# First feed-forward row block interleaved with the last four tiles, attention's output stored by tile, keys and values projected ahead of the queries

## The chip, the cores and the metric

The kernel runs on all 8 cores of one Trainium2 chip, without any exchange between them: core 2b + r takes batch b, and of its 4096 positions the 2048 of parity r in blocks of 64. The metric is the device time of the slowest core in microseconds; a row of the profile is from core 1, the slowest in the profiled execution.

## The reference, cut to what matters

```
qkv = x @ qkv_w.T + qkv_b                    # x: 4 x 4096 x 1024, 16 heads of 64
att = softmax(causal(q @ k.T / 8)) @ v
x1  = layernorm(x + att @ out_w.T + out_b)
P   = x1 @ U1                                # rank 256
H   = gelu(P @ V1 + b1)                      # 4096 wide
y   = layernorm(x1 + (H @ U2) @ V2 + b2)
```

## The kernel before

A core owns 2048 query rows and computes keys and values of all 4096 rows of its batch. Products of weights and activations are made of bf16 halves: an operand is split into a high part (ScalarE copies float32 to bf16) and a low part (VectorE subtracts), and `mm3` (L745) adds three matmuls. A loaded float32 piece of 512 KB is split so by one ScalarE instruction (item `ha`, `act_split`, L1026) and one of VectorE (`lt`, L1112). Three staging buffers `stg` hold such pieces, and SyncE, which issues every DMA, loads piece n + 3 when piece n is split (L635, L706).

The order of all work is one list of items that `WorkOrder.build` writes. Every engine walks this list and executes its own share of each item in order, so an item that waits holds up all later items of the same engine. `mm` is a quarter of one 512-wide accumulation (6 matmuls; a tile is four such pieces, 24 matmuls); `ev`/`lo` evict a projection tile; `qk`, `p`, `s`, `pv` are one group of attention; `n1` to `n6` finish one unit (a pair of heads for 512 queries); `al`, `al2`, `res`, `ln`, `ln2`, `x1s`, `tr`, `th`, `tl` are output projection, residual, norm and transposition of one tile of 128 rows. Accumulations rotate through three PSUM banks (F0, F1, O1); a tile can start when the bank of the third last one was evicted (`pe_give`).

Activations come in chunks of 512 columns: each 1024 rows of the sequence have one chunk of own rows (`x_ownT`) and two of all rows (`x_fullT`). `project` (L168) walks three chunks n = 0, 1, 2: in before chunk 0 is the own one and gives four query tiles, chunks 1 and 2 give four key and four value tiles each. `bounds` and `bound` compute, from squares of queries and keys, the number that is subtracted in the exponent; `bnd` (L765) is its matmul and waits for the fourth tile's square (L1052). A split chunk is also stored to `xs_scr` (item `xs`, L639, 2 MB), to be read back for the second half of the heads. Two chunk buffers `xb` alternate.

The kernel begins with a prologue (`project(0, 0)` alone, with one piece split per step for the first 15 steps). Then eight stages of attention follow, each merged with the projection of the next; the last is merged with tiles 0 to 11 of the output projection. After it the list holds tiles 12 to 15 (`end` in `build`), with the 18 pieces of V1, U2 and V2 split on every second step. A tile's 16 heads are read from `ats_scr` by item `al` (L672, two DMAs of 128x8x128). After the list come the loops of the feed-forward part: `pe_ffn`, the loop at the end of `act`, and `dve_ffn` go through m = 0 to 127 (4 row blocks of 512 rows, 32 blocks of 128 hidden columns): `pe_h` makes hidden block m (6 matmuls into S), ScalarE applies gelu (L996), VectorE subtracts for the low half (L1274), `pe_u2` multiplies block m - 1 by U2 (6 matmuls), and the outputs of a row block (`pe_y`, `dve_y`) come during the next block.

Of the kernel before, what the change touches and what calls it, by code (L numbers as in the profile page):

```python
# [18 lines left out]
class WorkOrder:  # L19
# [49 lines left out]
    def put(self, *item):  # L69
# [6 lines left out]
        if item[0] == "st":  # L76
            k = self.proj_no[item[1:]]
            if k % 20 == 19 or item[1][0] == "q" and k % 20 == 3:
                self.stored.add((item[1][0] == "q", k // 20))
# [88 lines left out]
    def project(self, R, j):  # L168

        out = []  # L170
        chunks = [3 * (4 * R + j), 3 * (4 * R + j) + 1, 3 * (4 * R + j) + 2]
        for n, x in enumerate(chunks):
            kinds = "q" if n == 0 else "kv"
            for kind in kinds:
                for i in range(4):
# [5 lines left out]
                    if (kind, i, n) == ("k", 0, 1):  # L181
                        out.append(self.both(out.pop(), self.bounds(("bq", R, j, 0))))
# [8 lines left out]
            if (R, j) == (0, 3):  # L191

                if n == 0:
                    out.append(lambda: self.weights("q", 14))
# [151 lines left out]
    def build(self):  # L346
        order = [("x", 0, 0), ("q", 0, 0)] + [("x", 0, k) for k in (1, 2, 3)]
        order += [("q", 0, i) for i in (1, 2, 3)]
        order += [("k", 0, 0)] + [("x", 1, k) for k in range(4)] + [("k", 0, i) for i in (1, 2, 3)]
        order += [("v", 0, i) for i in range(4)]  # L350
# [3 lines left out]
        order += [("v1", 0), ("u2", 0), ("v1", 1), ("u2", 1), ("v2", 0), ("v2", 1)]  # L354
        order += [(w, k) for k in range(2, 8) for w in ("v1", "u2")]
# [32 lines left out]
        ws = [("v1", 0), ("u2", 0), ("v1", 1), ("u2", 1), ("v2", 0), ("v2", 1)]  # L388
        ws += [(w, k) for k in range(2, 8) for w in ("v1", "u2")]
# [14 lines left out]
class Program:  # L404
# [4 lines left out]
    def __init__(self):  # L409
# [29 lines left out]
        self.ats = scr("ats_scr", [4, 8, 128, 2, 512])  # L439
# [20 lines left out]
        self.wsum = al("wsum", [128, 2, 2, 512])  # L460
# [6 lines left out]
        self.atst = [al(f"atst{i}", [128, 2, 512], BF16) for i in range(2)]  # L467
# [123 lines left out]
    def split_io(self, n):  # L591
# [4 lines left out]
        if kind == "x":  # L596
            x, k = tag[1], tag[2]
            j, m = divmod(x, 3)
            src = self.d_xoT[:, 2 * k:2 * k + 2, 512 * j:512 * j + 512] if m == 0 else \
                self.d_xfT[:, 2 * k:2 * k + 2, 512 * (2 * j + m - 1):512 * (2 * j + m)]  # L600
# [23 lines left out]
    def sp(self, e):  # L624
# [7 lines left out]
        for it in w.items:  # L632
# [17 lines left out]
            elif kind == "ql":  # L650
# [3 lines left out]
                if p % 4 == 0:  # L654
                    self.sp_stored(e, 20 * (4 * R + g) + 4)
# [57 lines left out]
    def sp_store(self, e, key):  # L713
# [10 lines left out]
        elif kind == "k":  # L724
            e.dma_start(out=self.ks[4 * R + i, j, :, :, 512 * (n - 1):512 * n], in_=o).then_inc(sem, 16)
        else:
            t = 4 * (n - 1) + i
# [22 lines left out]
    def pe(self, e):  # L750
        w, s = self.w, self.s
        for it in w.items:
# [5 lines left out]
            elif kind == "pv":  # L758
                self.pe_pv(e, k)
            elif kind == "bnd":  # L760
# [39 lines left out]
    def pe_fill(self, e, key, k):  # L800
# [4 lines left out]
        if key[0] in ("q", "k", "v"):  # L805
            kind, R, j, n, i = key
            x = 3 * (4 * R + j) + n
            if key == ("q", 0, 0, 0, 0) and k == 0:
# [15 lines left out]
        elif key[0] == "o":  # L824
            ti, dk = key[1], key[2]
            if k == 0 and dk == 0:
                e.wait_ge(s["c_att"][ti % 2], 32 * (ti // 2 + 1))
# [86 lines left out]
    def pe_h(self, e, m):  # L914
        w, s = self.w, self.s
        tb, fc = divmod(m, 32)
# [483 lines left out]
```

## Time and profile before

| | us |
|---|---|
| runs shown | 2610.74, 2624.69, 2629.39; median 2624.69 |
| the profiled execution's own time | 2615.31 |
| its span on core 1 (the slowest) | 2613.7 |
| spans of the 8 cores | 2582.5 to 2613.7 |
| TensorE busy in the span | 2422.4 (93%) |
| VectorE, ScalarE, GpSimd busy | 1242.5, 1044.6, 114.7 |

The span is from the first to the last instruction on the core; 1.6 us of the execution's time lie around it. The granted clock is the share of TensorE's higher level (2.4 GHz) in a stretch; 0.50 is the lower one (1.2 GHz). A matmul's own time is modelled and overlaps the next one's, so the distance of two starts is read and not the length.

### The profile page before, as it was taken

What the parts mean: (1) busy time and instruction counts of PE and PEld (TensorE: products, weight loads), DVE (VectorE), ACT (ScalarE), POOL (GpSimd) and SP (SyncE); (2) the same over time, 40 slices, a digit from 0 to 9 for tenths busy, and PEclk for the clock granted to TensorE, in tenths of its full rate; (3) what the DMA queues carried; (4) which work ended last, traced back from release to release, by engine and by line L of the source; (5) the groups of instructions that cost most, each with busy time, mean ns of one, the idle gap of its engine ahead of it and who ended that gap; (6) DMA issues with size and microseconds to landing.
All of it is one profiled execution on the core that took longest, in us unless ns stands there. A gap on an engine that the chain in (4) does not pass through costs nothing.

```text
span 2613.7 us, 37446 instructions; the slowest of 8 cores (2582.5 to 2613.7 us)
## 1 busy us (share of the span) xinstructions
PE 2422.4 (93%) x13800; PEld 959.9 (37%) x13800; DVE 1242.5 (48%) x1197; ACT 1044.6 (40%) x1294; POOL 114.7 (4%) x108
## 2 busy tenths in 40 slices
PE   5799999999998999899999999799999878999996
PEld 2344433433332333344334333233333333444432
DVE  3324365465555555333444555466566462243343
ACT  3334354454545555333543555344444231222211
POOL 0000000000000000000000000001011011010111
PEclk8899999999999999999999999899999989999998
DMA  7765563264334231323522422253321161010011
GB/s 208 201 200 156 155 226 127 67 218 126 120 111 153 90 105 41 131 91 112 191 101 69 162 86 85 80 166 106 89 85 53 45 201 49 1 65 32 33 65 49
DMA packets 181968, 290.91 MB, mean 111 GB/s; under 512 B 42912, under 2 KB 121888, under 8 KB 178720
## 3 DMA queue, kind: packets, MB, share of 16 engines
q1 hardware_dynamic: 181792, 288.52, 34.5%
q8 instruction: 115, 1.88, 0.3%
q14 instruction: 61, 0.50, 0.1%
HBM read 196.21 MB, written 92.27 MB: 110 GB/s over the span
## 4 chain that ended last, share of the span: by engine, by line
PE 80%; DMA 8%; DVE 3%; issue 3%; ACT 2%; POOL 1%; SPq 1%; DVEq 0%; ACTq 0%; POOLq 0%
PE O L890 18%; PE S L864 13%; PE F L746 9%; PE F L748 8%; PE F L747 8%; PE O L746 5%; PE O L748 5%; PE O L747 5%; PE S L746 3%; PE S L748 3%; PE S L747 3%; DMA stg<-x_fullT 2%; DMA arA<-x_scr 2%; DMA stg<-qkv_wT 2%; DMA vs_scr<-arA 1%
## 5 line engine op out<-in xcount | busy, mean ns | idle before, releaser
L1085 ACT ACTIVATE arB<-S,mneg 128x1024 f32<-128x1024 f32 (+6 forms) x640 | 586.1, 964 | 650.6 <-PE S L864 352.3
L890 PE MATMUL O<-arB 128*64 128x512 f32 (+7 forms) x2560 | 530.3, 535 | 17.0 <-ACT t L973 17.0
L1203 DVE TENSOR_TENSOR wsum<-wsum,arB 128x2048 f32<-128x2048 f32 x168 | 386.9, 2303 | 279.7 <-ACT arB L1085 279.1
L746 PE MATMUL F<-arA 128*128 128x512 bf16 x1080 | 420.3, 389 | 62.9 <-DMA arA<-ats_scr 23.9
L864 PE MATMUL S<-arB 64*128 64x512 bf16 (+7 forms) x3840 | 407.2, 342 | 24.0 <-ACT arB L1085 14.8
L747 PE MATMUL F<-arA 128*128 128x512 bf16 x1080 | 417.3, 386 | 0.0
L748 PE MATMUL F<-arA 128*128 128x512 bf16 x1080 | 417.2, 386 | 0.0
L864 PEld LDWEIGHTS S<-arB 64*128 64x128 bf16 x3840 | 149.0, 94 | 355.3 <-issue 251.6
L1203 DVE TENSOR_TENSOR tot<-tot,arB 128x512 f32<-128x512 f32 (+7 forms) x248 | 184.1, 742 | 178.7 <-ACT arB L1085 164.3
L890 PEld LDWEIGHTS O<-arB 128*64 128x64 f32 x2560 | 154.5, 137 | 292.6 <-issue 287.8
L746 PE MATMUL O<-arA 128*128 128x512 bf16 x520 | 201.1, 387 | 22.3 <-DVE arA L1168 10.2
L996 ACT ACTIVATE arA<-S,b 128x512 f32<-128x512 f32 x128 | 87.9, 687 | 291.6 <-PE S L748 287.7
L747 PE MATMUL O<-arA 128*128 128x512 bf16 x520 | 200.0, 385 | 0.0
L748 PE MATMUL O<-arA 128*128 128x512 bf16 x520 | 199.4, 383 | 0.0
L746 PEld LDWEIGHTS F<-arA 128*128 128x128 bf16 x1080 | 106.6, 99 | 237.7 <-issue 137.5
L1274 DVE TENSOR_TENSOR arA<-arA 128x512 bf16<-128x512 f32 x128 | 91.8, 719 | 209.5 <-ACT arA L996 197.5
L1112 DVE TENSOR_TENSOR arA<-stg,arA 128x1024 bf16<-128x1024 f32 x82 | 101.1, 1246 | 170.8 <-ACT arA L1026 170.8
L748 PEld LDWEIGHTS F<-arA 128*128 128x128 bf16 x1080 | 107.3, 99 | 133.5 <-issue 10.4
L746 PE MATMUL S<-arA,arB 128*128 128x512 bf16 x384 | 146.4, 381 | 6.2 <-DVE arA L1274 4.4
L748 PE MATMUL S<-arA,arB 128*128 128x512 bf16 x384 | 146.5, 382 | 0.0
L747 PEld LDWEIGHTS F<-arA 128*128 128x128 bf16 x1080 | 107.3, 99 | 105.2 <-issue 7.7
L747 PE MATMUL S<-arA,arB 128*128 128x512 bf16 x384 | 145.1, 378 | 0.0
(105 smaller groups left out, 1734.6 us busy)
## 6 DMA issues: line engine op xcount, KB each, us to landing
arB<-ks_scr SPq DMA_DIRECT2D x80, 512.0 KB, 4.3
arB<-vs_scr SPq DMA_DIRECT2D x80, 512.0 KB, 5.4
xs_scr<-arA SPq DMA_DIRECT2D x12, 2048.0 KB, 12.5
arA<-xs_scr SPq DMA_DIRECT2D x12, 2048.0 KB, 9.7
stg<-x_fullT SPq DMA_DIRECT2D x32, 512.0 KB, 5.8
ks_scr<-arA SPq DMA_DIRECT2D x64, 256.0 KB, 3.0
vs_scr<-arA SPq DMA_DIRECT2D x64, 256.0 KB, 3.3
stg<-qkv_wT SPq DMA_DIRECT2D x24, 512.0 KB, 5.4
```

Source lines behind the costliest of these rows:

```text
L746: e.matmul(out, lh, rh, start=start, stop=False)
L747: e.matmul(out, lh, rl, start=False, stop=False)
L748: return e.matmul(out, ll, rh, start=False, stop=stop)
L864: last = e.matmul(self.S[par][:, h, q0:512], kt[hp, a], qt[hp, b, q0:512], start=(a + b == 0), stop=(a == 1 and d < 0))
L890: last = e.matmul(self.O[0][64 * h:64 * h + 64, q0:512], vt[:, 64 * h:64 * h + 64], p[:, h, q0:512], start=(cc == 0), stop=(cc == 8 * g + 7))
L996: e.activation(out=self.h32[m % 4], in_=self.S[0][:, m % 2], func=AF.Gelu_apprx_tanh, bias=self.b1[:, fc:fc + 1], scale=1.0).then_inc(s["a ...
L1085: e.activation(out=self.p32[G % 2][:, par, :, q0:512], in_=self.S[par][:, :, q0:512], func=AF.Exp, bias=self.mneg[:, u:u + 1], scale=0.125 ...
L1112: e.tensor_tensor(lo, st, hi, ALU.subtract).then_inc(s["v_ls"], 1)
L1203: e.tensor_tensor(out, a, b, ALU.add).then_inc(self.s["v_sum"], 1)
L1274: e.tensor_tensor(self.hl[m % 4], self.h32[m % 4], self.hh[m % 4], ALU.subtract).then_inc(s["v_hl"], 1)
```

## The change

Three edits.

**Keys and values first.** Chunk 0 of `project` is now of all rows and gives keys and values; chunk 1 is the own one and gives the queries; chunk 2 is as before. The first twenty pieces to be split stand in the same order of need. Addresses (`split_io`, the stores of keys and values, the columns of `kst`), the count at which queries are known to be stored (12 for 4) and the place of the weights of the second half's queries follow from it.

**Attention's output in memory by tile.** `ats_scr` is laid out by tile of 128 rows, so a unit's store writes 4 pieces of 512 bytes to each partition's place and a tile is read by one DMA of 4 KB for each partition; it was two DMAs of 256-byte pieces.

**First row block among the last tiles.** The steps m = 0 to 31 of the feed-forward part stand in the list, as items `h` and `u2`, from the eighth step of tile 12 on: `h` m, then about two steps of the tiles, then `u2` m - 1, and a piece of weights is split on every second m. The loops after the list begin at m = 32. To be free by then, the hidden blocks use the memory of `wsum` and `totl`.

```
@@ project
-            kinds = "q" if n == 0 else "kv"
+            kinds = "q" if n == 1 else "kv"
@@ build
-        order = [("x", 0, 0), ("q", 0, 0)] + [("x", 0, k) for k in (1, 2, 3)]
-        order += [("q", 0, i) for i in (1, 2, 3)]
-        order += [("k", 0, 0)] + [("x", 1, k) for k in range(4)] + [("k", 0, i) for i in (1, 2, 3)]
-        order += [("v", 0, i) for i in range(4)]
+        order = [("x", 0, 0), ("k", 0, 0)] + [("x", 0, k) for k in (1, 2, 3)]
+        order += [("k", 0, i) for i in (1, 2, 3)] + [("v", 0, i) for i in range(4)]
+        order += [("q", 0, 0)] + [("x", 1, k) for k in range(4)] + [("q", 0, i) for i in (1, 2, 3)]
...
-        for n, f in enumerate(end):
-            if ws and n % 2 == 0:
+        for n, f in enumerate(end[:8]):
+            if n % 2 == 0:
                 self.do_split(self.ls_no[ws.pop(0)])
             f()
             self.step()
-        for t in ws:
-            self.do_split(self.ls_no[t])
-            self.step()
+        rest = end[8:]
+        done = 0
+        for m in range(32):
+            self.put("h", m)
+            if m % 2 == 0 and ws:
+                self.do_split(self.ls_no[ws.pop(0)])
+            upto = len(rest) * (m + 1) // 32
+            for f in rest[done:upto]:
+                f()
+                self.step()
+            done = upto
+            if m > 0:
+                self.put("u2", m - 1)
         self.flush()
@@ Program.__init__
-        self.ats = scr("ats_scr", [4, 8, 128, 2, 512])
+        self.ats = scr("ats_scr", [4, 4, 128, 8, 2, 128])
...
-        self.h32 = [cut(A, 16 + 2 * i, 2).bitcast(F32) for i in range(4)]
-        self.hh = [cut(A, 16 + 2 * i, 2).rearrange("p (t two) -> p t two", two=2)[:, :, 1] for i in range(4)]
-        self.hl = [cut(A, 24 + i, 1) for i in range(4)]
+
+        self.h32 = [cut(wsumb, 2 * i, 2).bitcast(F32) for i in range(4)]
+        self.hh = [cut(wsumb, 2 * i, 2).rearrange("p (t two) -> p t two", two=2)[:, :, 1] for i in range(4)]
+        self.hl = [self.totl[i // 2][:, i % 2] for i in range(4)]
@@ sp
-                e.dma_start(out=self.ats[g, p], in_=self.atst[k % 2]).then_inc(s["c_at"][k % 2], 16)
+                e.dma_start(out=self.ats[g, :, :, p].rearrange("c p h t -> p c (h t)"),
+                            in_=self.atst[k % 2].rearrange("p c h t -> p c (h t)")).then_inc(s["c_at"][k % 2], 16)
...
-                src = self.ats[g, :, :, :, 128 * c:128 * c + 128].rearrange("a p h t -> p a h t")
-                for h in range(2):
-                    e.dma_start(out=self.att[k % 2][:, :, h], in_=src[:, :, h]).then_inc(s["c_att"][k % 2], 16)
+                e.dma_start(out=self.att[k % 2], in_=self.ats[g, c]).then_inc(s["c_att"][k % 2], 16)
@@ pe_ffn
-        for m in range(128):
+        for m in range(32, 128):
             self.pe_h(e, m)
-            if m > 0:
-                self.pe_u2(e, m - 1)
-            if m >= 32 and 4 <= m % 32 < 12:
+            self.pe_u2(e, m - 1)
+            if 4 <= m % 32 < 12:
@@ act
+            elif kind == "h":
+                self.act_gelu(e, k)
```

On SyncE's queue in the prologue, after the first 2 MB store of a split chunk, there stood before (`stg<-qkv_wT` and `stg<-x...` are pieces to be split, `xs_scr<-arA` is the store of a chunk, `qs_scr` and `ks_scr` take finished queries and keys; each waits for the split of the piece three ahead of it):

```order
L639 DMA xs_scr<-arA 128x8192 [waits v_ls]
L706 DMA stg<-qkv_wT 128x8x128 [waits v_ls]
L706 DMA stg<-x_fullT 128x2x512 [waits v_ls] x4
L706 DMA stg<-qkv_wT 128x8x128 [waits v_ls]
L723 DMA qs_scr<-arA 128x1024 [waits v_bank]
L706 DMA stg<-qkv_wT 128x8x128 [waits v_ls] x2
L639 DMA xs_scr<-arA 128x8192 [waits v_ls]
L706 DMA stg<-qkv_wT 128x8x128 [waits v_ls] x2
L723 DMA qs_scr<-arA 128x1024 [waits v_bank]
L706 DMA stg<-qkv_wT 128x8x128 [waits v_ls] x2
```

and now, from the same store on:

```order
L649 DMA xs_scr<-arA 128x8192 [waits v_ls]
L715 DMA stg<-qkv_wT 128x8x128 [waits v_ls] x5
L715 DMA stg<-x_ownT 128x2x512 [waits v_ls]
L734 DMA ks_scr<-arA 256x1x512 [waits v_bank]
L715 DMA stg<-x_ownT 128x2x512 [waits v_ls] x3
L715 DMA stg<-qkv_wT 128x8x128 [waits v_ls]
L734 DMA ks_scr<-arA 256x1x512 [waits v_bank]
L715 DMA stg<-qkv_wT 128x8x128 [waits v_ls] x2
L649 DMA xs_scr<-arA 128x8192 [waits v_ls]
```

The second store of a chunk stood ahead of the last four pieces of the prologue (two, then two more, of `qkv_wT`); it now stands behind the last of them.

On SyncE at the start of the last stage, where the first tile of the output projection is read (`ats_scr` is attention's output, `out_wT` its weights, `ks_scr` and `vs_scr` keys and values), there stood before:

```order
L741 DMA arB<-ks_scr 128x2048 [waits t_pv]
L742 DMA arB<-vs_scr 128x1024
L672 DMA arA<-ats_scr 128x8x128 [waits t_bank,c_at0,c_at1]
L672 DMA arA<-ats_scr 128x8x128
L706 DMA stg<-out_wT 128x1024 [waits v_ls] x3
```

and now:

```order
L750 DMA arB<-ks_scr 128x2048 [waits t_pv]
L751 DMA arB<-vs_scr 128x1024
L681 DMA arA<-ats_scr 128x2048 [waits t_bank,c_at0,c_at1]
L715 DMA stg<-out_wT 128x1024 [waits v_ls] x3
L687 DMA arA<-x_own 128x1024 [waits c_st0,c_st1,c_st2,c_st3]
```

One DMA stands where two stood, and the pieces of `out_wT` behind it move up by one issue.

On ScalarE after the second piece of U2 (`arB<-stg` splits weights, `arA<-F` and `arA<-O` of 128x4x128 are transposed rows, `wsum<-S` is gelu), there stood before:

```order
L1026 ACTIVATE arB<-stg1 128x4x256 [waits c_stg1]
L1026 ACTIVATE arB<-stg2 128x1024 [waits c_stg2]
L1026 ACTIVATE arB<-stg0 128x1024 [waits c_stg0]
L985 ACTIVATE arA<-F0 128x4x128 [waits t_bank]
L1026 ACTIVATE arB<-stg1 128x2x512 [waits c_stg1]
L985 ACTIVATE arA<-F1 128x4x128 [waits t_bank]
L1026 ACTIVATE arB<-stg2 128x4x256 [waits c_stg2]
L1026 ACTIVATE arB<-stg0 128x2x512 [waits c_stg0]
```

and now:

```order
L1046 ACTIVATE arB<-stg1 128x4x256 [waits c_stg1]
L1019 ACTIVATE wsum<-S0,b1 128x512 [waits t_h,v_sum]
L1046 ACTIVATE arB<-stg2 128x2x512 [waits c_stg2]
L1019 ACTIVATE wsum<-S0,b1 128x512 [waits t_h] x2
L1046 ACTIVATE arB<-stg0 128x4x256 [waits c_stg0]
L1001 ACTIVATE arA<-F0 128x4x128 [waits t_bank]
L1001 ACTIVATE arA<-F1 128x4x128 [waits t_bank]
L1019 ACTIVATE wsum<-S0,b1 128x512 [waits t_h]
L1019 ACTIVATE wsum<-S0,b1 128x512 [waits t_h,t_u2,v_hl]
L1046 ACTIVATE arB<-stg1 128x2x512 [waits c_stg1]
```

The gelus of the first row block stood behind the whole list; now they stand between the splits and the evictions of the tiles.

## Rows read from the trace of the kernel before

**Rows 1.** The page's first part: busy us (share of the span) xinstructions.
```profile
PE 2422.4 (93%) x13800; PEld 959.9 (37%) x13800; DVE 1242.5 (48%) x1197; ACT 1044.6 (40%) x1294; POOL 114.7 (4%) x108
```

**Rows 2.** Windows: busy PE, PEld, DVE, ACT, POOL; granted clock; DMA share; GB/s.
```profile
0.00:65.00 65.00, 34.89 (x120) 13.40 (x120) 21.39 (x27) 20.16 (x21) 0.19 (x4) 0.89 0.75 208
...
2200.00:2300.00 100.00, 100.00 (x459) 44.19 (x457) 29.46 (x45) 26.31 (x39) 0.82 (x2) 1.00 0.00 1
```

**Rows 3.** Timeline of PE, prologue: start, us, what [idle before <-releaser].
```profile
78.31 0.62 PE L765 MATMUL O<-arA,ones 128*32 128x512 bf16 x4 [15.04 <-ACT arA L1052]
```

**Rows 4.** Chain that ended last, 40 to 80 us: start, us, what.
```profile
47.13 5.61 DMA stg<-qkv_wT
...
55.28 13.90 DMA stg<-qkv_wT
...
71.72 4.16 DMA stg<-qkv_wT
```

**Rows 5.** Timeline of SyncE's queue, prologue: the second store of a chunk.
```profile
53.03 0.53 SPq L639 DMA_DIRECT2D xs_scr<-arA  x1
```

**Rows 6.** DMA issues of the run: count, KB each, median us from issue to landing.
```profile
arB<-ks_scr SPq DMA_DIRECT2D x80, 512.0 KB, 4.3
...
xs_scr<-arA SPq DMA_DIRECT2D x12, 2048.0 KB, 12.5
...
arA<-ats_scr SPq DMA_DIRECT2D x32, 256.0 KB, 5.6
```

**Rows 7.** Timeline, SyncE's queue and PE, start of the last stage.
```profile
1688.86 2.48 SPq L672 DMA_DIRECT2D arA<-ats_scr  x2
...
1697.70 0.59 PE L746 MATMUL F<-arA 128*128 128x512 bf16 x1 [13.74 <-DMA arA<-ats_scr]
...
1701.71 0.58 PE L746 MATMUL F<-arA 128*128 128x512 bf16 x1 [1.28 <-DVE arA L1112]
```

**Rows 8.** Timeline, SyncE's queue and PE, the read for tile 12.
```profile
2092.99 1.36 SPq L672 DMA_DIRECT2D arA<-ats_scr  x2
...
2098.92 0.59 PE L746 MATMUL F<-arA 128*128 128x512 bf16 x1 [10.16 <-DMA arA<-ats_scr]
```

**Rows 9.** Window from tile 12's first matmul to the gelu of m = 32.
```profile
2098.92:2276.22 177.30, 158.88 (x714) 71.72 (x715) 66.45 (x85) 46.60 (x62) 17.62 (x14) 0.94 0.28 84
```

**Rows 10.** Timeline of PE: a tile's first matmul, transposes after its last, the next tile.
```profile
2070.98 0.38 PE L746 MATMUL F<-arA 128*128 128x512 bf16 x1
...
2076.16 0.60 PE L786 MATMUL F<-ident,arA 128*128 128x128 f32 x4
...
2077.37 0.38 PE L746 MATMUL F<-arA 128*128 128x512 bf16 x1 [0.18 <-issue]
```

**Rows 11.** Timeline of ScalarE: gelus of m = 32 and 33, and a copy.
```profile
2276.22 0.69 ACT L996 ACTIVATE arA<-S,b 128x512 f32<-128x512 f32 x1 [1.94 <-PE S L748]
2278.85 0.69 ACT L996 ACTIVATE arA<-S,b 128x512 f32<-128x512 f32 x1 [1.94 <-PE S L748]
2279.44 1.08 ACT L1008 ACTIVATE arA<-S 128x512 bf16<-128x512 f32 x2
```

**Rows 12.** Waits of PE from 2098 to 2277 us: us in total, times, longest.
```profile
PE O L746 <- DVE arA L1168: 7.2, 1, 7.2
PE F L786 <- DVE arA L1163: 3.8, 1, 3.8
```

**Rows 13.** Timeline of VectorE: start and end of one tile's norm.
```profile
2112.73 0.69 DVE L1175 BATCH_NORM_STATS2 bns<-arA 128x6 f32<-128x512 f32 x1
...
2115.53 0.81 DVE L1163 TENSOR_SCALAR arA<-arA,mv 128x1024 f32<-128x1024 f32 x1 [1.21 <-POOL mv L1350]
```

**Rows 14.** The page's costliest groups: the low half of a hidden block.
```profile
L1274 DVE TENSOR_TENSOR arA<-arA 128x512 bf16<-128x512 f32 x128 | 91.8, 719 | 209.5 <-ACT arA L996 197.5
```

**Rows 15.** Lines of ScalarE: the only load of a table at the gelus.
```profile
L996 ACT ACT_TABLE_LOAD x1 | 1.3, 1283 | 2.6 <-PE S L748 2.6
```

**Rows 16.** Waits of PE from 2300 to 2345 us, where outputs come beside hidden blocks.
```profile
PE O L746 <- DVE arA L1274: 3.0, 4, 1.3
```

More of the change, by code:

```diff
@@ L77, in put @@
             k = self.proj_no[item[1:]]
-            if k % 20 == 19 or item[1][0] == "q" and k % 20 == 3:
+            if k % 20 == 19 or item[1][0] == "q" and k % 20 == 11:
                 self.stored.add((item[1][0] == "q", k // 20))
@@ L180, in project @@
                     self.chunk_last[x] = key
-                    if (kind, i, n) == ("k", 0, 1):
-                        out.append(self.both(out.pop(), self.bounds(("bq", R, j, 0))))
+                    if (kind, i, n) == ("k", 0, 2):
+                        out.append(self.both(out.pop(), self.bounds(("bq", R, j, 1))))
                     elif (kind, i) == ("v", 0):
@@ L353, in build @@
         order += [("wo", i) for i in range(8)] + [("u1", i) for i in range(2)]
-        order += [("v1", 0), ("u2", 0), ("v1", 1), ("u2", 1), ("v2", 0), ("v2", 1)]
-        order += [(w, k) for k in range(2, 8) for w in ("v1", "u2")]
+        ws = [(w, k) for k in range(8) for w in ("v1", "u2")] + [("v2", 0), ("v2", 1)]
+        order += ws
         self.ls = [(t, None) for t in order]
@@ L459, in __init__ @@
         self.rowb = al("rowb", [128, 1024])
-        self.wsum = al("wsum", [128, 2, 2, 512])
+        wsumb = al("wsum", [128, 4096], BF16)
+        self.wsum = wsumb.bitcast(F32).rearrange("p (s h q) -> p s h q", s=2, h=2)
         self.totb = [al(f"tot{i}", [128, 2048], BF16) for i in range(2)]
@@ L466, in __init__ @@
         self.t32 = al("t32", [128, 512])
-        self.atst = [al(f"atst{i}", [128, 2, 512], BF16) for i in range(2)]
+        self.t4 = self.t32.rearrange("p (c t) -> p c t", c=4)
+        self.atst = [al(f"atst{i}", [128, 4, 2, 128], BF16) for i in range(2)]
         self.arA = al("arA", [128, 92 * KB], BF16)
@@ L759, in pe @@
                 self.pe_pv(e, k)
+            elif kind == "h":
+                self.pe_h(e, k)
+            elif kind == "u2":
+                self.pe_u2(e, k)
             elif kind == "bnd":
@@ L807, in pe_fill @@
             x = 3 * (4 * R + j) + n
-            if key == ("q", 0, 0, 0, 0) and k == 0:
+            if key == ("k", 0, 0, 0, 0) and k == 0:
                 e.wait_ge(s["c_const"], 64)
@@ L916, in pe_h @@
         tb, fc = divmod(m, 32)
+        if m == 0:
+            e.wait_ge(s["a_exp"], 2 * len(w.groups))
         if tb == 0 and fc % 4 == 0:
@@ L966, in act @@
                 self.act_ev(e, k)
+            elif kind == "h":
+                self.act_gelu(e, k)
             elif kind == "qk":
@@ L987, in act, with act_gelu @@
                              bias=0.0, scale=1.0).then_inc(s["a_th"], 1)
-        for m in range(128):
-            tb, fc = divmod(m, 32)
-            e.wait_ge(s["t_h"], m + 1)
-            if m == 0:
-                e.wait_ge(s["t_bank"], w.n_banks)
-            if m >= 4:
-                e.wait_ge(s["t_u2"], m - 3)
-                e.wait_ge(s["v_hl"], m - 3)
-            e.activation(out=self.h32[m % 4], in_=self.S[0][:, m % 2], func=AF.Gelu_apprx_tanh,
-                         bias=self.b1[:, fc:fc + 1], scale=1.0).then_inc(s["a_g"], 1)
-            if tb > 0 and fc == 1:
-                self.act_q2(e, tb - 1)
-        self.act_q2(e, 3)
+        for m in range(32, 128):
+            self.act_gelu(e, m)
+            if m % 32 == 1:
+                self.act_q2(e, m // 32 - 1)
+        self.act_q2(e, 3)
+    def act_gelu(self, e, m):
+        w, s = self.w, self.s
+        fc = m % 32
+        e.wait_ge(s["t_h"], m + 1)
+        if m == 0:
+            e.wait_ge(s["v_sum"], w.sums[-1])
+        if m >= 4:
+            e.wait_ge(s["t_u2"], m - 3)
+            e.wait_ge(s["v_hl"], m - 3)
+        e.activation(out=self.h32[m % 4], in_=self.S[0][:, m % 2], func=AF.Gelu_apprx_tanh,
+                     bias=self.b1[:, fc:fc + 1], scale=1.0).then_inc(s["a_g"], 1)
     def act_q2(self, e, tb):
@@ L1114, in dve @@
                 self.dve_lo(e, k)
+            elif kind == "h":
+                self.dve_h(e, k)
             elif kind == "n3":
@@ L1268, in dve_ffn @@
         s = self.s
-        for m in range(128):
+        for m in range(32, 128):
             tb, fc = divmod(m, 32)
-            e.wait_ge(s["a_g"], m + 1)
-            if m >= 4:
-                e.wait_ge(s["t_u2"], m - 3)
-            e.tensor_tensor(self.hl[m % 4], self.h32[m % 4], self.hh[m % 4], ALU.subtract).then_inc(s["v_hl"], 1)
-            if tb > 0 and fc == 2:
+            self.dve_h(e, m)
+            if fc == 2:
                 self.dve_q2(e, tb - 1)
-            if tb > 0 and 5 <= fc < 15:
+            if 5 <= fc < 15:
                 self.dve_y(e, 8 * (tb - 1), fc - 5)
@@ L1281, in dve_ffn, with dve_h @@
             self.dve_y(e, 24, k)
+    def dve_h(self, e, m):
+        s = self.s
+        e.wait_ge(s["a_g"], m + 1)
+        if m == 0:
+            e.wait_ge(s["t_bank"], self.tno[31])
+        if m >= 4:
+            e.wait_ge(s["t_u2"], m - 3)
+        e.tensor_tensor(self.hl[m % 4], self.h32[m % 4], self.hh[m % 4], ALU.subtract).then_inc(s["v_hl"], 1)
     def dve_q2(self, e, tb):
```

24 lines of the change are left out of this document (11 added, 13 removed).

## The prediction

> **What bounds the kernel.** I read the page's shares first, then windows, then TensorE's waits by line and in order of time, and the chain of waits only inside the stretches that the edits touch. TensorE is busy for 2422 of 2613.7 us, every other engine for less than half [rows 1]. So the end moves only where TensorE stands still or runs at its lower clock level. In the dense part it does neither: 100.0 busy of 100 us at a granted clock of 1.00 [rows 2]. The lost time lies in a few places, and the edits go to three of them: the prologue (34.9 busy of the first 65 us [rows 2]), the two reads of attention's output that TensorE waits for [rows 7, 8], and the stretch from tile 12 to the end of the first feed-forward row block [rows 9].
>
> **Keys and values first.** The reader would expect a gain because eight tiles instead of four can run on the first chunk. The rows say otherwise. TensorE's longest wait there is 15.04 us, for an eviction on ScalarE (L1052) [rows 3], not for data: ScalarE takes splits and evictions in the order of the list, and the fourth tile's eviction stands behind the split of the twentieth piece. The edit leaves that position as it is, since both lists split one piece per step. What differs is what is ahead of the last pieces on the DMA queue. In the chain, the seventeenth piece took 13.90 us where the fourteenth took 5.61 [rows 4], and 2.25 us ahead of it a 2 MB store of a chunk was issued [rows 5], of a kind that takes 12.5 us [rows 6]. The changed queue puts this store behind the twentieth piece. So the seventeenth should take about 5.61, and the twentieth, which took 4.16 us after the store had cleared [rows 4], about 5.61 as well: 13.90 + 4.16 - 2 x 5.61 = 6.84. The wait of 15.04 becomes about 8.2, and everything behind it moves up by **6.8 us**, since the 15 tiles that are left follow each other without a wait. Bounds: 0, if what follows on the queue takes the store's place, and 13.90 - 5.61 = 8.3, if only the seventeenth piece changes. I take 6.8, whose two durations are rows of the same chain. The store itself then runs beside pieces that are needed some 40 us later. All stages after the prologue keep their instructions' places; only the kind of the tiles in them changes, so I count nothing there (a rival below does).
>
> **Attention's output by tile.** Where the last stage begins, two DMAs are issued in 2.48 us and TensorE starts 8.84 us after the first issue [rows 7]. One DMA of 4 KB per partition has its nearest row in the load of keys, 512 KB in 4.3 us [rows 6]: half the issue and 4.3 make 5.5, 3.3 less. But the second quarter of that tile waits for a weight piece [rows 7], which moves up only by the issue saved, 1.2, and by what the lighter read leaves of the queue. Between 1.2 and 3.3 I take **2.5**; the floor is 0. At tile 12 the wait ended 5.93 us after the issue [rows 8]; 0.37 of issue, as for other single DMAs, or half of 1.36 = 0.68, and 4.3 make 4.7 to 5.0, so **1.0** less, between 0 and 1.6. The other reads are hidden behind attention. The stores, now in 512-byte pieces, are not shown in any row; between the last one and the read for tile 12 three tiles of 5.18 us [rows 10] stand in the list, so I price them at nothing, and some microseconds more for each would still be hidden.
>
> The Trainium skill (DMA: Bandwidth & Descriptors, "Why small descriptors are slow (HBM only)") counts for a 256-byte piece 8 cycles of data and 3 of overhead. By it a read of 5.6 us would shrink to an estimated 4.1 and each of these two terms would be 0.2 larger; rows 6 have 4.3 for the nearest load, and the sum goes by that.
>
> **First row block among the last tiles.** From tile 12's first matmul to the gelu of m = 32 before took 177.3 us, of which 158.9 were busy [rows 9]. The work in it at full clock: 12 tiles (8 of output projection, 4 of `u`) at 2076.16 - 2070.98 = 5.18 us [rows 10] are 62.2; 32 steps of `h` and `u2` at 2278.85 - 2276.22 = 2.63 us [rows 11] are 84.2; five pairs of transposes at 2077.37 - 0.18 - 2076.16 = 1.03 [rows 10] are 5.2. That is 151.6, so 25.7 us are lost: 18.4 idle, and 7.3 at the lower clock level behind the idle gaps, of which there were three large ones (10.2 [rows 8], 7.2 and 3.8 with what follows it [rows 12]). With `h` and `u2` between the tiles the waits for residuals, norms and reads get cover. What stays: a slow start behind the wait of tile 12, a third of 7.3, 2.4. Then two places where the chain on VectorE is longer than its new cover. After tile 12: gelu 0.69 [rows 11], low half 0.72 [rows 14], norm 3.6 (2112.73 to 2116.34 [rows 13]) and three subtractions of some 0.7, 7.1 in all, against a pair of transposes and four half steps of 1.31 on TensorE, 6.3: 0.8. At tile 15: two half steps, 0.69, 0.72 and 3.6, 7.6, against the same 6.3: 1.3. Another 1.2 for what the rows don't show. The gain is 25.7 - 5.7 = **20.0 us**, between 8 (each of the 31 `u2` waits 0.4 more) and 23.3 (only the slow start stays).
>
> ScalarE has 46.6 busy in these 177 us and VectorE 66.5 [rows 9], so neither becomes the bound on average. Queued behind a gelu that waits are the splits and the transposes' copies, behind a low half on VectorE the residuals and norms.
>
> A rule that speaks against mixing gelu into this list: the Trainium skill (ScalarE: Activation LUTs, "Table sets: the hidden batching unit") has functions grouped by table set, since each change of set is a load. Here one load stands for all 128 gelus [rows 15] though copies come between them [rows 11]; the same section says that cheap functions such as copy lie in every set, which agrees. As a mechanism: two loads of 1.28 us [rows 15] for each of 32 steps would be 82 us, and the time 2615.3 - 30.3 + 82 = 2667. I give it 1 in 100.
>
> **The sum.** 6.8 + 2.5 + 1.0 + 20.0 = 30.3. Against the profiled execution's own 2615.3 that is 2585.0, 1.16% less. The median of the runs shown is 2624.7, 0.36% above that execution, so a median of the changed kernel is forecast at 2585.0 x 1.0036 = 2594.3.
>
> **The rivals** (times against 2615.3, in brackets on the scale of the median).
> - The prologue keeps its wait: the store was not the cause, or the pieces of `qkv_wT`, now five in a row, take as long. For it speaks that the positions on ScalarE are the same; against it 13.90 beside 5.61. Sum 23.5, 2591.8 (2601).
> - Half of the tail's gain: `h` and `u2` come in order with res, norms and splits, and each wait on VectorE now holds TensorE too. Gain 10, sum 20.3, 2595.0 (2604).
> - The third chunk comes late. Its pieces could be split after the fourth tile and now only after the eighth, with four tiles of cover instead of eight. Against it: the first chunk of the next projection had just four tiles of cover before, and TensorE never waited there for a split piece. At 2 us for each of seven projections, 14 are given back: 2599.0 (2608).
> - Slower: in the interleaved block every `u2` waits for its low half (L1274), as happens where outputs share VectorE with hidden blocks: 4 waits in 45 us, the longest 1.3 [rows 16]. At 1.3 for each of 31 steps, 40.3 us, the time is 2625.3 (2635). It decides from 1.0 us per step on (30.3 / 31). Against it: there each step has 2.6 us of TensorE work, here about 4.7, so the cover is larger.
>
> **How the numbers follow.** The forecast has 0.55, the prologue's rival 0.18, half the tail 0.15, the late chunk 0.06, slower 0.05, table loads 0.01. A measurement of this kernel can tell about 1% from no change, 26 us here. The forecast lies beyond that by 4 us; with its terms' bounds I take 0.8 of it as faster by over 1%, and a third of the prologue's rival and a fifth of the tail's: 0.44 + 0.06 + 0.03, about 0.53. Slower by over 1% holds only the table loads and the far end of the slower rival: 0.03. Within 1%: 0.44. The best bounds together are 8.3 + 3.3 + 1.6 + 23.3 = 36.5, 2579 against the profiled execution; the range begins there at 2579 and reaches to 2614, past the late chunk on the scale of the median.
>
> **What would show it.** In the changed trace TensorE's wait at the first `bnd` should be about 8 us, the seventeenth piece land in some 6 us, and the prologue's last tile end about 7 us earlier. The first matmul of the output projection should come 5 to 7 us after its read is issued. From tile 12's first matmul to the gelu of m = 32 should take about 157 us with a granted clock near 1.00 and waits of 1 to 2 us at the first `u` tile and the last transposes, none regularly at `u2`. The forecast is wrong if that stretch takes over 165 us, if the wait at the first `bnd` stays at 15, or if a wait for the split of a third chunk appears within a stage.

## The result, and the profile after

The changed kernel takes 2604.3 us (median of 12 runs) beside 2624.8 us of the kernel before in the same job. The ratio is 0.9941, 95% interval [0.9912, 0.9969]: 0.6% faster, some 15 us, where 1.16% and 30 us were forecast. In some executions of every kernel the cores of one die or both show a lower granted clock and take longer; all ratios and intervals leave these out, the two medians do not, and in the job of the first four runs below one die was in that state in every execution. The profiled execution took 2601.42 us; its slowest core, 5, has a span of 2599.8 us. Means over the eight cores of the two profiled executions show where the time went (a unit's eviction is ScalarE's copy of its output out of PSUM, `t<-O`, L973, now L989):

| | forecast us | measured us |
|---|---|---|
| start of the prologue's first `bnd`: 77.6, now 70.3 | -6.8 | -7.3 |
| stage 0, between the second and third unit's eviction (35.3, now 44.2) | 0 | +8.9 |
| stage 4, the same two units (35.3, now 39.3) | 0 | +4.0 |
| wait for the first read of attention's output: 13.95, now 12.52 | -2.5 | -1.4 |
| wait for the read of tile 12: 9.85, now 8.95 | -1.0 | -0.9 |
| last unit's eviction to the gelu of m = 32: 222.6, now 207.5 | -21.0 | -15.1 |
| mean of the spans: 2597.2, now 2585.9 | -30.3 | -11.3 |

(The next to last row holds tile 12's read; forecast 20.0 + 1.0. Without counting that read twice the rows above the last add up to -10.9.)

The prologue did what was forecast. On core 5, TensorE's wait at the first `bnd`, the page's chain of waits and SP's queue:

```profile
69.75 0.62 PE L778 MATMUL O<-arA,ones 128*32 128x512 bf16 x4 [7.92 <-ACT arA L1072]
```
```profile
53.93 4.67 DMA stg<-x_ownT
...
61.15 6.17 DMA stg<-qkv_wT
```
```profile
61.60 0.76 SPq L649 DMA_DIRECT2D xs_scr<-arA  x1
```

The seventeenth piece takes 4.67 us and the twentieth 6.17, together 10.84 where 18.06 stood [rows 4] and 11.2 were forecast; the wait of [rows 3] is 7.92 us, and the 2 MB store of [rows 5] is now issued behind the twentieth piece. The loss lies in the stages, which were priced at nothing. Core 5, windows (columns: stretch, its length, busy us and instructions of PE, PEld, DVE, ACT, POOL, granted clock, DMA share, GB/s):

```profile
200.00:300.00 100.00, 93.66 (x587) 40.85 (x587) 45.02 (x50) 42.35 (x60) 1.24 (x1) 0.95 0.40 130
```

Before, core 1 had no idle time in the same window:

```profile
200.00:300.00 100.00, 100.00 (x647) 44.28 (x645) 46.86 (x53) 42.83 (x61) 1.24 (x1) 1.00 0.47 148
```

The timeline of core 5 at the idle stretch in it, stage 0, PE, then ScalarE, then VectorE:

```profile
246.92 0.40 PE L778 MATMUL F<-arA,ones 128*32 128x512 bf16 x4
...
253.66 0.58 PE L755 MATMUL O<-arA 128*128 128x512 bf16 x1 [6.34 <-DVE arA L1218]
```
```profile
244.14 2.00 ACT L1046 ACTIVATE arA<-stg 128x1024 bf16<-128x1024 f32 x2
248.50 1.06 ACT L1046 ACTIVATE arA<-stg 128x1024 bf16<-128x1024 f32 x1 [2.37 <-DMA stg<-x_fullT]
249.47 0.70 ACT L996 ACTIVATE atst<-t,qkvb 128x512 bf16<-128x512 f32 x1
250.08 0.67 ACT L1069 ACTIVATE arA<-O,qkvb 128x512 bf16<-128x512 f32 x1
```
```profile
244.04 3.35 DVE L1141 RECIPROCAL s<-F 128x512 f32<-128x512 f32 x1
247.49 0.69 DVE L1144 TENSOR_TENSOR t<-t,s 128x512 f32<-128x512 f32 x1
248.10 1.22 DVE L1132 TENSOR_TENSOR arA<-stg,arA 128x1024 bf16<-128x1024 f32 x1
249.24 0.68 DVE L1161 TENSOR_REDUCE kst<-F 128x1 f32<-128x512 f32 x1
249.84 2.35 DVE L1132 TENSOR_TENSOR arA<-stg,arA 128x1024 bf16<-128x1024 f32 x2
252.10 0.74 DVE L1156 SCALAR_TENSOR_TENSOR atst<-t,qkvb,atst 128x512 bf16<-128x512 f32 x1
252.77 0.74 DVE L1218 SCALAR_TENSOR_TENSOR arA<-O,qkvb,arA 128x512 bf16<-128x512 f32 x1
```

TensorE has issued the bound of the queries (L778) and wants the next key tile's bank. That bank is freed by the eviction of the tile before, L1069 on ScalarE and L1218 on VectorE. On ScalarE it stands behind three splits, one of which waits for its DMA, and behind the unit's norm (L996). VectorE ends the wait: it has no idle time in these rows, and L1218 stands there behind the reciprocal of 3.35 us, the splits' low halves (L1132) and the norm's low half (L1156). The matmuls that follow the gap run at the lower clock level, 0.63 us each where 0.38 is usual (granted clock 0.50 from 253.66 to 258.86). Stage 4 has the same wait on the same pair, without splits; there the norm itself waits for the reciprocal:

```profile
1183.88 0.72 ACT L996 ACTIVATE atst<-t,qkvb 128x512 bf16<-128x512 f32 x1 [2.95 <-DVE t L1144]
1184.51 0.67 ACT L1069 ACTIVATE arA<-F,qkvb 128x512 bf16<-128x512 f32 x1
```
```profile
1186.75 0.38 PE L755 MATMUL F<-arA 128*128 128x512 bf16 x1 [2.75 <-DVE arA L1218]
```

The start of the last stage, SP's queue and then PE, answers to [rows 7]:

```profile
1690.26 0.36 SPq L737 DMA_DIRECT2D vs_scr<-arA  x1
1694.55 0.33 SPq L750 DMA_DIRECT2D arB<-ks_scr  x1
...
1696.49 0.43 SPq L681 DMA_DIRECT2D arA<-ats_scr  x1
```
```profile
1703.98 0.58 PE L755 MATMUL F<-arA 128*128 128x512 bf16 x1 [13.63 <-DMA arA<-ats_scr]
```

Of the wait of 13.63 us, 7.5 follow the issue of the read. The other 6.1 lie ahead of it: SP waits for the store of values, issued at 1690.26, to land before it issues the loads of keys and values, and the read stands behind those. At tile 12 it is alike; there SP waits to issue the second of two stores of finished rows (L690), and the read stands behind it:

```profile
2085.70 11.89 SPq L690 DMA_DIRECT2D x_scr<-arA  x2
2097.78 0.32 SPq L681 DMA_DIRECT2D arA<-ats_scr  x1
```
```profile
2103.77 0.58 PE L755 MATMUL F<-arA 128*128 128x512 bf16 x1 [10.22 <-DMA arA<-ats_scr]
2132.33 0.38 PE L755 MATMUL O<-arA 128*128 128x512 bf16 x1 [3.78 <-DVE arA L1190]
2237.97 0.63 PE L799 MATMUL F<-ident,arA 128*128 128x128 f32 x4 [1.93 <-DVE arA L1185]
2266.34 0.38 PE L755 MATMUL S<-arA,arB 128*128 128x512 bf16 x1 [0.41 <-DVE arA L1208]
```

The last three of these are all of TensorE's waits over 0.4 us in the interleaved stretch, whose window (columns as above) answers to [rows 9]:

```profile
2103.77:2268.00 164.23, 158.03 (x714) 71.25 (x715) 68.78 (x85) 44.60 (x62) 19.22 (x14) 0.96 0.27 90
```

### The profile page after: what moved, and what is told of

Read it like the earlier page. It is cut to its first block, busy times and chain, and to the rows that moved or that the text cites. A ratio compares the mean times of both kernels' runs of the same rounds, so it can differ in the third digit from the quotient of the medians.

```text
span 2599.8 us, 37432 instructions; the slowest of 8 cores (2565.9 to 2599.8 us)
## 1 busy us (share of the span) xinstructions
PE 2423.3 (93%) x13800; PEld 959.1 (37%) x13800; DVE 1241.2 (48%) x1197; ACT 1040.5 (40%) x1294; POOL 117.1 (5%) x108
## 2 busy tenths in 40 slices
DMA packets 163280, 290.91 MB, mean 112 GB/s; under 512 B 9888, under 2 KB 105248, under 8 KB 160032
## 4 chain that ended last, share of the span: by engine, by line
PE 81%; DMA 8%; DVE 3%; issue 3%; ACT 3%; POOL 1%; SPq 1%; ACTq 0%; DVEq 0%; POOLq 0%
PE O L903 19%; PE S L877 13%; PE F L755 9%; PE F L756 8%; PE F L757 8%; PE O L755 5%; PE O L757 5%; PE O L756 5%; PE S L755 3%; PE S L757 3%; PE S L756 3%; DMA stg<-x_ownT 2%; DMA arA<-x_scr 2%; DMA stg<-qkv_wT 2%; DMA vs_scr<-arA 1%
## 5 line engine op out<-in xcount | busy, mean ns | idle before, releaser
L877 PE MATMUL S<-arB 64*128 64x512 bf16 (+7 forms) x3840 | 409.8, 344 | 20.9 <-ACT arB L1105 15.2
L1019 ACT ACTIVATE wsum<-S,b 128x512 f32<-128x512 f32 x128 | 87.9, 687 | 331.5 <-PE S L757 331.5
L1309 DVE TENSOR_TENSOR totl<-wsum 128x512 bf16<-128x512 f32 x128 | 91.8, 718 | 223.9 <-ACT wsum L1019 208.9
L1132 DVE TENSOR_TENSOR arA<-stg,arA 128x1024 bf16<-128x1024 f32 x82 | 101.0, 1245 | 168.4 <-ACT arA L1046 168.3
L1218 DVE SCALAR_TENSOR_TENSOR arA<-F,qkvb,arA 128x512 bf16<-128x512 f32 x65 | 48.6, 748 | 150.2 <-ACT arA L1072 149.9
L1046 ACT ACTIVATE arA<-stg 128x1024 bf16<-128x1024 f32 x82 | 85.3, 1056 | 81.5 <-DMA stg<-qkv_wT 29.3
L755 PE MATMUL S<-arA,arB 128*128 128x512 bf16 x256 | 97.1, 379 | 0.4 <-DVE arA L1208 0.4
```

The costliest lines, as they stand in the source:

```text
L755: e.matmul(out, lh, rh, start=start, stop=False)
L877: last = e.matmul(self.S[par][:, h, q0:512], kt[hp, a], qt[hp, b, q0:512], start=(a + b == 0), stop=(a == 1 and d < 0))
L1019: e.activation(out=self.h32[m % 4], in_=self.S[0][:, m % 2], func=AF.Gelu_apprx_tanh, bias=self.b1[:, fc:fc + 1], scale=1.0).then_inc(s["a ...
L1046: e.activation(out=hi, in_=st, func=AF.Copy, bias=0.0, scale=1.0).then_inc(s["a_ls"], 1)
L1132: e.tensor_tensor(lo, st, hi, ALU.subtract).then_inc(s["v_ls"], 1)
L1218: e.scalar_tensor_tensor(o[:, 1], bank, self.qkvb[:, c:c + 1], o[:, 0], ALU.add, ALU.subtract).then_inc(s["v_bank"], 1)
```

## The experiments

Ratios are to the kernel before in the same job. The first runs of keys and values first, of keys first in the first query block, of attention's output and of the interleaved block give waits of cores 4 to 7 alone; all but attention's output have a second run, which gives the ratio.

**Keys and values first alone.** The hunks that set the order of the tiles (`kinds = "q" if n == 1 else "kv"` and what follows from it) applied to the kernel before.

> The kernel before with keys and values first and nothing else of the change. Theory A (the prologue's gain is given back in the stages): the first wait for an eviction in the prologue falls from about 14 us to 7 to 10, but the third chunk of a projection, whose pieces are now split under four tiles instead of eight, comes late: a wait of about 6 us in stage 0 and one of about 3 us in stage 4 that the kernel before does not have. Net 0 to 8 us slower than before. Rival B (these two waits come from the other two parts of the change, or from the moved store): no such waits here, and the kernel is about 7 us faster than before.

> Keys and values first alone, a second time. Theory A: not faster than the kernel before, 0 to 8 us slower, since the waits of 6.3 us in stage 0 and 2.8 us in stage 4, with the slower matmuls behind them, give back the prologue's 7. Rival B (the prologue's gain reaches the end): 5 to 7 us faster.

Measured: ratio 1.0025 [1.0004, 1.0045], 1 to 12 us slower. Mean waits: 9.1 at the first `bnd`, 6.34 in stage 0, 2.76 in stage 4. Core 0 of the second run:

```profile
71.38 0.62 PE L764 MATMUL O<-arA,ones 128*32 128x512 bf16 x4 [9.87 <-ACT arA L1051]
...
253.27 0.58 PE L745 MATMUL O<-arA 128*128 128x512 bf16 x1 [6.34 <-DVE arA L1195]
...
1165.07 0.38 PE L745 MATMUL F<-arA 128*128 128x512 bf16 x1 [2.75 <-DVE arA L1195]
```

The two waits belong to this part, and they cost more than its gain. Rival B falls.

**The 2 MB store moved, the order kept.**

```
-            if tag[0] == "x" and tag[2] == 3:
+            if tag[0] == "x" and tag[2] == 3 and tag[1] != 1:
                 self.after(1, "xs", tag[1])
+            if item[1] == 19:
+                self.after(1, "xs", 1)
```

> The kernel before, its order of tiles unchanged, with one edit: the 2 MB store of the second chunk stands on SP's queue behind the issue of the twentieth piece. Theory A (this store, and not the order of the tiles, makes the prologue's wait): the first wait for an eviction falls from about 14 us to 7 to 10, as in the changed kernel, no wait of 6 us in stage 0 and none of 3 us in stage 4; 6 to 8 us faster than the kernel before. Rival B (eight tiles on the first chunk are what covers the pieces): the wait stays at 13 us or more.

Measured: 0.9977 [0.9965, 0.9989], 3 to 9 us faster; the mean wait at the first `bnd` falls from 15.2 to 9.3, and no wait appears in stages 0 and 4. The store's place alone gives most of the prologue's gain: the first `bnd` starts 5.2 us earlier in the mean, 7.3 in the changed kernel. Theory A holds.

**Keys first in the first query block only.** `own` is the chunk that the queries read.

```
-            kinds = "q" if n == 1 else "kv"
+            own = 1 if j == 0 else 0
+            kinds = "q" if n == own else "kv"
...
```

> The changed kernel with keys and values first only in the projections of the first query block (the prologue and its counterpart for the second half of the heads); the other projections take the queries first, as before the change. Theory A (the loss in stages 0 and 4 comes from the third chunk's late pieces): the waits of 6.3 us in stage 0 and 2.8 us in stage 4 vanish, the prologue's gain stays, 8 to 13 us faster than the changed kernel, 23 to 28 us faster than the kernel before. Rival B (the loss belongs to the store or the queue, not to the order of the tiles): the wait in stage 0 stays and the time is that of the changed kernel.

> Keys first only in the first query block, with the other two parts, a second time. Theory A: 22 to 28 us faster than the kernel before; the two reads listed earlier are each worth 4 to 7 us beyond it. Rival B: 16 us, as the changed kernel.

Measured: 0.9934 [0.9908, 0.9959], 17 us (11 to 24) faster than before. The waits in stages 0 and 4 are gone on all cores and the wait at the first `bnd` stays at 8.7. The time is under the 22 to 28 expected and its interval overlaps that of the changed kernel, so what it gains over that kernel is shown by the waits (and by the two stretches between evictions, 35.3 us each as before) and not settled by the time.

**Attention's output by tile alone.** The hunks on `ats`, `atst`, `n4` to `n6` and `al`.

> The kernel before with attention's output stored by tile and read with one transfer, nothing else. Theory A (the read stands behind other work on SP's queue, so its own length matters little): the wait at the start of the last stage falls by 1 to 2 us and that for tile 12 by about 1, 2 to 3 us in all, not separable from no change. Rival B (the 256-byte pieces were what the wait consisted of): both waits fall to half, 10 us or more in all.

Measured, waits of cores 4 to 7 alone: 12.6 at the last stage's start and 8.9 for tile 12, where cores 4 to 7 had 13.7 and 9.9 in the profile of the kernel before. That is theory A's 1 to 2 us and 1 us; rival B falls. The time gives no verdict.

**The interleaved row block alone.** The hunks on `build`'s tail, `h32`, `hl`, `pe_ffn`, `act_gelu` and `dve_h`.

> The kernel before with the first row block interleaved among the last four tiles, nothing else. Theory A (this part carries the whole measured gain): 13 to 16 us faster than before. Rival B (the parts need each other, since the read for tile 14 stands in the interleaved stretch): under 10 us.

> The interleaved row block alone, a second time. Theory A: 13 to 16 us faster than the kernel before, as measured from the last attention unit to the gelu of m = 32 in the changed kernel. Rival B: under 10.

Measured: 0.9965 [0.9940, 0.9990], 9 us (3 to 16) faster. In its trace the stretch from the last unit's eviction to the gelu of m = 32 is 207.6 us in the mean, 15.0 less than before and as much as in the changed kernel, which is theory A's 13 to 16; the time's interval holds both theories.

**The two reads listed earlier**, on top of keys first in the first query block; one run for each and one for both.

```
-            if dk == 0 and ti not in (11, 15):
+            if dk == 0 and ti != 15:
                 out.append(lambda: self.put("al", ti + 1))
...
+        if item[0] == "st" and self.proj_no[item[1:]] == 159:
+            self.items.append(("al", 0))
...
+            if (u, b) == (28, 3) and self.lt_put < self.ls_no[("wo", 2)] + 1:
+                break
```

> The kernel with keys first only in the first query block, and attention's read for tile 12 listed among tile 11's matmuls, ahead of the store of tile 11's rows. Theory A (the read waits behind the two stores of finished rows on SP, not for its data): it is issued about 11 us earlier, TensorE's wait of 8 to 10 us for it vanishes, 9 to 12 us faster than the same kernel without this edit. Rival B (the read waits for the last attention output or for its buffer): the wait stays within 2 us of what it was.

> The kernel with keys first only in the first query block, and at the start of the last stage attention's first read and the next three weight pieces listed ahead of the last store of values and the two loads of keys and values that wait for it. Theory A (the read stands on SP behind loads that wait for a store to land): TensorE's wait of 12 to 13.6 us falls to 5 to 7, the following waits for weight pieces stay under 4 us in all, 4 to 8 us faster than the same kernel without this edit. Rival B (the weight pieces set the start whatever the read does): what the read gives is taken by the wait for the second weight piece, under 2 us faster.

> Keys first only in the first query block, with both reads listed earlier. Theory A (the places are independent): the gains add, 14 to 19 us faster than keys first only in the first query block without them, 37 to 45 us faster than the kernel before. Rival B (what is won before is waited for later, at the tail's norms or at the end): under 10 us faster than that kernel.

Measured: tile 12's read earlier 0.9905 [0.9879, 0.9931], 25 us; the first read earlier 0.9903 [0.9887, 0.9920], 25 us; both 0.9857 [0.9837, 0.9877], 37 us (32 to 43) faster than before. Beyond the 17 us of the kernel without them, which ran in another job, that is 7, 8 and 20, with intervals too wide to tell these from the sizes expected. The traces of these three runs, of one job, give the sizes. The stretch between two evictions that holds the first read is 84.9 us with tile 12's read alone and 79.4 with both, 5.5 less; that from the last unit's eviction to the gelu of m = 32 is 207.0 with the first read alone and 201.8 with both, 5.2 less. For tile 12 the wait vanishes on every core, but it is partly passed on. PE of core 3, the run with tile 12's read alone:

```profile
2087.95 0.58 PE L765 MATMUL S<-wsum,arB 128*128 128x512 bf16 x1 [3.44 <-DVE totl L1319]
2102.14 0.58 PE L765 MATMUL O<-arA 128*128 128x512 bf16 x1 [3.78 <-DVE arA L1200]
```

The first `u2` now waits 3.44 us for its low half (3.3 to 4.0 over the cores), where no such wait was: of the 8.5 us that the read costs in the mean of the run without this edit, 5.2 are won and not the 9 to 12 expected. At the start of the last stage, core 3 of the run with the first read alone, SP's queue and PE:

```profile
1674.27 0.33 SPq L695 DMA_DIRECT2D arA<-ats_scr  x1
1674.91 0.37 SPq L751 DMA_DIRECT2D vs_scr<-arA  x1
1677.19 2.60 SPq L729 DMA_DIRECT2D stg<-out_wT  x3
1680.96 0.33 SPq L764 DMA_DIRECT2D arB<-ks_scr  x1
```
```profile
1679.79 0.58 PE L769 MATMUL F<-arA 128*128 128x512 bf16 x1 [4.79 <-DMA arA<-ats_scr]
1685.53 0.59 PE L769 MATMUL F<-arA 128*128 128x512 bf16 x1 [3.03 <-DVE arA L1146]
```

TensorE starts 5.5 us after the issue on this core, and its wait is 4.79. On six of the eight cores the read lands after 3.7 to 3.9 us, and what ends the wait of 3.4 is the low half of a weight piece. In the mean the wait is 3.7, where the run of the same job without this edit has 12.3; the second weight piece then costs 2.9 to 4.3 (3.03 here), where it cost 1.3 to 3.0. Theory A holds for the first read (4 to 8 expected, 5.5 measured) and in kind for tile 12's, whose gain is smaller than expected. The two gains add: against the kernel with neither edit, from the other job, the same stretches are 5.6 and 5.3 shorter. Their sum by the traces, 10.7, is under the 14 to 19 expected.

**More cover in the interleaved stretch**, on top of both reads.

```
-            if m > 0:
-                self.put("u2", m - 1)
+            if m > 1:
+                self.put("u2", m - 2)
...
-        out = [lambda: None, lambda: None]
+        out = [lambda: None] * (8 if g == 2 else 2)
```

> The kernel with keys first only in the first query block and both reads listed earlier, and in the interleaved stretch two more edits: each u2 stands two steps behind its h instead of one, and the first u tile has six empty places more ahead of it. Theory A (the waits of 3.4 to 4.4 us at the first u2 and 3.8 us at the first u tile are lack of cover for the chains gelu to low half and norm to transposes): both fall under 1.5 us, 4 to 8 us faster than the kernel without these two edits, 37 to 42 us faster than the kernel before. Rival B (the chains slip with the matmuls that are put between): under 2 us faster.

Measured: 0.9855 [0.9822, 0.9888], 38 us faster than before. The wait at the first `u` tile is gone on all cores. The first `u2` tile waits 1.1 us; the second waits 2.5 to 3.0 on six cores, over the 1.5 of theory A, and 0.9 on cores 2 and 3. The ratio is that of the kernel without these edits, and the intervals are too wide to tell 4 us from nothing. The traces do tell: from the last unit's eviction to the gelu of m = 32 the mean is 194.8 us, where it was 201.8, and what follows has the same length. That is 7.0 us, the size of theory A, and rival B falls.

## Why the prediction was half right

The forecast was 30.3 us, and the mean of the spans fell by 11.3. The difference is 12.9 lost in two stages that had been counted as nothing, 5.9 less in the tail with tile 12's read and 1.1 less at the first read; on the other side stand 0.5 more in the prologue and 0.4 that the table does not place. The measured median, 2604.3, lies inside the stated 2579 to 2614 because that range was wide enough for the rivals' prices.

**Prologue: right, mechanism and size.** -6.8 forecast, -7.3 measured. On core 5 the seventeenth piece took 0.9 less than the 5.61 forecast and the twentieth 0.6 more, so that the sum fits so closely is in part luck. The run with the moved store shows that the store ahead of the seventeenth piece was the cause, and the rival "the prologue keeps its wait" falls.

**"All stages after the prologue keep their instructions' places … so I count nothing there": wrong.** It cost 12.9 us, 8.9 in stage 0 and 4.0 in stage 4. Only the kind of the tiles was looked at. With the queries' tiles in the middle, their bound (`bnd`, a bank of its own) moves to the third chunk's first key tile, and in these two stages a unit's sums (`n2`) have just taken a bank too. With three banks, `open` for the next key tile then runs the items that were listed for later, one after the other, until the first key tile is closed. The order of ScalarE shows it, the changed kernel first (an exponential, three splits, the norm L996, the eviction), then before:

```
L1105 ACTIVATE arB<-S,mneg 128x2x320 [waits t_s]
L1046 ACTIVATE arA<-stg 128x2x512 [waits c_stg1]
L1046 ACTIVATE arA<-stg 128x2x512 [waits c_stg2]
L1046 ACTIVATE arA<-stg 128x2x512 [waits c_stg0]
L996 ACTIVATE atst<-t,qkvb 128x4x128 [waits v_t32]
L1069 ACTIVATE arA<-O,qkvb 128x512 [waits t_bank,c_st0]

L1085 ACTIVATE arB<-S,mneg 128x2x320 [waits t_s]
L1026 ACTIVATE arA<-stg 128x2x512 [waits c_stg1]
L980 ACTIVATE atst<-t,qkvb 128x512 [waits v_t32]
L1049 ACTIVATE arA<-F,qkvb 128x512 [waits t_bank,c_st0]
```

Two splits are pulled forward past the eviction that TensorE waits for. They are pieces of the next projection's first chunk; no piece of the third chunk is waited for, so the prediction's sign for the late chunk did not appear. Over the whole program `open` has to pull work forward three times in the kernel before and five times in the changed one; the two added are these two tiles. The run of keys and values first alone has the same five and the same two waits; every other run has three and neither wait. The rival "the third chunk comes late" named the place of the loss within a stage but not its cause or its size: it forecast 2 us in each of seven projections, and it was 12.9 in two of them together. That its 14 us in all come so near is chance. Theory A of the runs above gave the third chunk's cover as the cause for both waits as well; that is wrong, as stage 4 splits nothing and stage 0 splits another chunk. The bank clash is read from the order and the rows; a run that removes the clash but keeps the order of the tiles was not tried. How the 6.34 divides is an estimate from core 5: from the start of the reciprocal to TensorE's next matmul 9.62 us pass in stage 0 and 7.16 in stage 4, so 2.5 go to the splits; TensorE also came to its wait 1.1 us sooner, and 2.75 are as in stage 4.

**First read of attention's output: -2.5 forecast, -1.4 measured.** The step that failed is the one from "half the issue and 4.3 make 5.5" to the wait: TensorE's first matmul came 7.1 to 8.4 us after the issue (8.7 to 9.6 before), where 5 to 7 had been named. In the changed kernel the read follows 2 MB of loads issued just before it; listed ahead of them it lands in 3.7 to 5.3 us. And a shorter read touches only that part of the wait: 6.1 of core 5's 13.63 us lie ahead of the issue. The row that shows SP waiting there was in the trace of before as well and was not followed up the queue.

**Read of tile 12: -1.0 forecast, -0.9 measured in the mean.** From issue to start 4.1 to 6.0 us pass over the cores, where 5.2 to 6.1 passed before and 4.7 to 5.0 were forecast; on the slowest core the time did not fall (5.99 us, where [rows 8] give 5.93). The stretch that holds this read ends no sooner for it: 207.5 us here and 207.6 in the run that interleaves and keeps the old read.

The rule that the prediction cited from the Trainium skill (DMA: Bandwidth & Descriptors, "Why small descriptors are slow (HBM only)") is not borne out or refuted here. Packets under 512 bytes fall from 42912 to 9888 by the pages of the profile, and the one read of a tile now lands in 4.5 to 5.4 us (a core's median; 5.5 to 5.9 for each of the two before), later than both the 4.1 estimated by that rule and the 4.3 of [rows 6].

**Interleaved tail: -20.0 forecast, -13.1 on the slowest cores (177.3 to 164.2), about -14 in the mean (-15.0 in the run of this part alone).** The window stays under the 165 named as the bound, if by 0.8 us only; the mechanism is right and two sizes are off. First, the wait at the first `u` tile: 0.8 forecast, 3.78 measured. The norm was taken as 3.6 from one row [rows 13]; here it takes 6.4, since its last step takes 2.75 us instead of 0.81 and the steps ahead of it have a split between them. In the kernel before that step had two lengths on core 1: 0.80 or 0.81 us nine times and 2.75 to 2.86 seven times, 1.67 in the mean; the row that was used was one of the short ones. VectorE and GpSimd in the changed kernel:

```profile
2123.92 0.69 DVE L1197 BATCH_NORM_STATS2 bns<-arA 128x6 f32<-128x512 f32 x1
...
2127.53 2.75 DVE L1185 TENSOR_SCALAR arA<-arA,mv 128x1024 f32<-128x1024 f32 x1 [0.91 <-POOL mv L1378]
```
```profile
2127.39 2.34 POOL L1360 TENSOR_TENSOR arA<-arA,rowb 128x1024 f32<-128x1024 f32 x1
```

Second, the lower clock (0.96 granted where near 1.00 had been named): 158.03 busy against 151.6 at full clock are 6.4 us where 2.4 were kept, since every gap, not only the first, is followed by slow matmuls. The last transposes (1.93 for 1.3) and the gap of 0.41 add 1.0, and the 1.2 kept for the unknown were not needed: 3.0 + 4.0 + 1.0 - 1.2 = 6.8, the 6.9 that are missing. The gain lies between the forecast and the rival "half of the tail's gain", closer to the rival's 10 than to the forecast's 20. The slower rival (1.3 us at each `u2`) falls: no `u2` waits over 0.4 us on core 5 of the changed kernel, as forecast. So does the rival of table loads: one load of 1.28 us (L1019) stands for all 128 gelus, as before.

## What to carry to other kernels

Where an order changes kind at a fixed place, ask which buffers the new kind claims there and who else claims one: a planner that pulls work forward to free a buffer puts a wait into a stretch that had none. Before a transfer that is waited for is made shorter, read its queue back to the instruction ahead of it; listing the two reads earlier shortened their stretches by 5.5 and 5.2 us, while fewer and larger pieces had taken 1.4 and 0.9 off their waits. Before a duration is taken from one row, look at all instances of its line: here the line had two lengths.

## What the runs showed of the hardware

The last step of the norm on VectorE takes 0.81 us alone and 2.75 us when it starts 0.14 us after a GpSimd addition of 2.34 us: from the start of the first to the end of the second pass 2.89 us, where their durations alone add to 3.15. On core 1 of the kernel before, all seven long ones began 0.04 to 0.15 us after the start of such an addition, and none of the nine short ones began during one. Two rows of a long one there:

```profile
1766.36 2.75 DVE L1163 TENSOR_SCALAR arA<-arA,mv 128x1024 f32<-128x1024 f32 x1 [1.21 <-POOL mv L1350]
```
```profile
1766.22 2.35 POOL L1332 TENSOR_TENSOR arA<-arA,rowb 128x1024 f32<-128x1024 f32 x1
```

The Trainium skill (SBUF — State Buffer, "SBUF: two separate sides") has GpSimd and some VectorE instructions, those in a 2-port mode or, beside a GpSimd instruction that reads SBUF, with two SBUF inputs, share one pair of ports that whichever starts first holds for its whole instruction. These rows agree, but for the 0.26 us by which 2.89 falls short of 3.15.
